# One low part of tanh for all of q, projecting loops of three steps a pass, and two ScalarE jobs moved behind the third stage's tanh

## The chip, the cores and the metric

One Trainium2 chip, all eight cores. Each core takes 8 of the 64 rows of the batch and holds all weights; the cores exchange nothing. The metric is the device time in microseconds of the slowest core. The kernel before takes 471.94 us (median of three runs, 470.07 to 472.10).

## What is computed

Two layers in sequence over T = 64 time steps, each with a residual, on x of shape (64, 64, 512):

```python
# layer 0: GRU cell over time, state starts from cond
gi = x_t @ W_ih + b_ih;  gh = h @ W_hh + b_hh          # 512 -> 3 * 512
r = sigmoid(i_r + h_r);  z = sigmoid(i_z + h_z);  n = tanh(i_n + r * h_n)
h = (1 - z) * n + z * h;  x_t = x_t + h
# layer 1: coupled oscillators, one Runge-Kutta step of order 4 a time step
d(q, p) = (q - q**3 / 3 - p + drive + tanh(q) @ coupling.T + bias, EPSILON * (q + ALPHA - BETA * p))
# four stages with drive = x_t; then q, p clipped to +-20; x_t = x_t + q
```

Both recurrences run in float32 accuracy. The kernel gets that from float16 matmuls by splitting each operand in a high part and a low part.

## The kernel before, in words

A core keeps everything in SBUF, features on the 128 partitions (K = 4 blocks of 128 for the 512 features) and B = 8 batch rows on the free axis, so a state is 128x32. For each operand v there is `hi` = v rounded to float16 and `lo` = the rest. One product needs two passes over the weights: the low weights against the moving columns that hold the high part, and the high weights against columns that hold both.

**Prologue.** SyncE loads x (four chunks of 16 steps), the weights and the biases. ScalarE and VectorE split the weights (L433 to L440, L572 to L587). TensorE projects the first chunk of x (L355 to L364, L379 to L386) and makes the first gates (L389 to L404).

**A time step t.** Layer 1 of step t and layer 0 of step t + 1 (called u in the code) run interleaved. TensorE's order is written out in `step()` (L407 to L414): `coupling`, gate r, `coupling`, gate n, `coupling`, gate z, `coupling`. Here `coupling()` (L319 to L337) is one Runge-Kutta stage's product with tanh(q): 16 matmuls with low weights and 16 with high weights, in halves by input block (`half0`, `half1`) and by output half. `gate()` is 32 matmuls with W_hh. In `coupling()` TensorE waits on one counter, `th_parts`, four times a stage: for 1 and 2 before the low weights' matmuls of `half0` and `half1`, for 3 before the high weights' matmuls of `half0`, for 4 before those of `half1`. VectorE counts it up: `tanh_hi` of half 0, `tanh_hi` of half 1, `tanh_lo` of half 0, `tanh_lo` of half 1.

**A stage on the other engines.** VectorE sums each half's products out of PSUM (`stage_end`, a reduce, L689 to L695), ScalarE takes tanh of each half into its own PSUM bank (`tanh`, L469 to L472, banks `ps_th[0]` and `ps_th[1]`, 128x16 in each) and then the square (L474). VectorE makes the two high parts (`tanh_hi`, L649 to L652) and the two low parts (`tanh_lo`, L654 to L657) in float16. Then come `stage_part`, the sums of the gate whose matmuls have just ended, and `stage_rest`, and the next pair of reduces. Between stage 3 of step t and stage 0 of step t + 1 TensorE has no gate left to do. In that place z's tanh, `new_h_part` (L638), `new_h` and `drive` lie on VectorE between the reduces and the `tanh_hi`.

**The input projection.** Each chunk of 16 steps of x has to be multiplied with W_ih before its steps begin. From chunk 1 on this is done in M3 = 12 pieces (`project`, L366 to L377, 8 matmuls into `ps_gi`), one behind each of 12 consecutive steps. ScalarE takes each piece's low sums (`store_gi_low`, L448, in stage 0) and VectorE stores the piece (`store_gi`, L589, in stage 1). ScalarE also scales x for the chunk ahead (`scale_x`, L442 to L446) in four steps of each chunk (t mod 16 = 4 to 7, behind r's tanh in stage 1).

**What sets the order.** VectorE, ScalarE and GpSimd run code that Python unrolled over all 64 steps, each in the order written (L766 to L843, L514 to L553, L898 to L935), held together by semaphores. TensorE alone runs loops: a `Fori` of plain steps, then a `Fori` of 12 steps with `project(c, m)`, for each of the chunks 1 to 3, then the last 16 steps less one (L417 to L429). The plain ones are steps 0 to 2, 15 to 18, 31 to 34 and 47 to 62, the projecting ones 3 to 14, 19 to 30 and 35 to 46. m is a register, so each matmul of `project` finds its weights through a register.

```python
            for c in range(1, CHUNKS):
                first_piece = next(t for t in range(T) if piece_of(t) == [c * M3])
                with nc.tensor.Fori(at, first_piece):
                    step()
                with nc.tensor.Fori(0, M3) as m:
                    step()
                    project(c, m)
                at = first_piece + M3
            with nc.tensor.Fori(at, T - 1):
                step()
```

ScalarE's stage 1 ends with `gate_tanh(u, r_tanh, ...)` (L538) and `scale_x` (L540), ahead of stage 2's tanh. VectorE reads r_tanh in `gate_n_reset` (L631 to L636), between the two reduces of stage 2, and waits for it there by name in step 0 only.

Of the kernel before, what the change touches and what calls it, by code (L numbers as in the profile page):

```python
# [9 lines left out]
ALU = mybir.AluOpType  # L10
# [55 lines left out]
def gru_rk4_kernel(nc, x_in, cond_in, wih_in, whh_in, cpl_in, bih_in, bhh_in, bias_in, out):  # L66
# [21 lines left out]
    with ExitStack() as ctx:  # L88
# [61 lines left out]
        ps_th = [bank("ps_th0"), bank("ps_th1")]  # L150
# [77 lines left out]

        def half_of(w, i):

            return w[:, i // 2, i % 2 * (N3 // 2):(i % 2 + 1) * (N3 // 2)]


        first_banks = [ps_th[0][:, :], ps_th[1][:, :], ps_gi[:, :]] + [ps_chain[:, i * 512:(i + 1) * 512] for i in (1, 0, 2)]
# [60 lines left out]
        def _(pe):  # L295
# [23 lines left out]
            def coupling():  # L319
# [11 lines left out]
                pe.wait_ge(th_parts, 3)  # L331
                coupling_blocks(hi, half0, 0)
                pe.wait_ge(th_parts, 4)
                pe.sem_inc(th_parts, -4)
# [83 lines left out]
            for c in range(1, CHUNKS):  # L418
                first_piece = next(t for t in range(T) if piece_of(t) == [c * M3])
                with nc.tensor.Fori(at, first_piece):  # L420
                    step()
                with nc.tensor.Fori(0, M3) as m:
                    step()
                    project(c, m)
# [7 lines left out]
        def _(act):  # L432
# [36 lines left out]
            def tanh(t, s, a):  # L469
                i = 4 * t + s  # L470
                act.wait_ge(q_ready[a], i) if i else act.wait_ge(q_loaded, 2)
                nc.scalar.activation(ps_th[a][:, 0:HB], stage_input(s)[:, cols(a)], ACT.Tanh, scale=1 / UNIT).then_inc(th_ready[a], 1)  # L472
# [41 lines left out]
            for t in range(T):  # L514
# [23 lines left out]
                if u < T:  # L538
                    gate_tanh(u, r_tanh, r_sum, r_sum_ready, r_ready, 0.5)
                for c, k in half_x_block_of(t):  # L540
                    scale_x(c, k)

                stage_begins(t, 2)
                if u < T:
                    times(b_term[:, 1, :], y[:, 1, :], B_Y1, b_term_ready[1])
                    times(b_term[:, 2, :], q[:, 2, :], B_Q2, b_term_ready[2])
                times(q_third[:, 1, :], q[:, 2, :], 2.0 / 3, q_third_ready)

# [9 lines left out]
        def _(dve):  # L558
# [72 lines left out]
            def gate_n_reset(u):  # L631

                if u == 0:
                    dve.wait_ge(r_ready, 1)
# [14 lines left out]
            def tanh_hi(t, s, a):  # L649
                dve.wait_ge(th_ready[a], 4 * t + s + 1)  # L650
                nc.vector.tensor_scalar(th16[:, blocks(a), TH_HI], by_block(ps_th[a][:, 0:HB]), TH_SCALE[s], None,  # L651
                                        op0=ALU.mult).then_inc(th_parts, 1)  # L652

            def tanh_lo(t, s, a):  # L654
                dve.wait_ge(th_parts, a + 1)
                fma(th16[:, blocks(a), TH_LO], by_block(ps_th[a][:, 0:HB]), TH_SCALE[s], th16[:, blocks(a), TH_HI], th_parts,
                    ALU.subtract)  # L657
# [85 lines left out]
            tanh_lo(0, 0, 0)  # L743
            tanh_lo(0, 0, 1)
# [21 lines left out]
            for t in range(T):  # L766
# [5 lines left out]
                if t > 0:  # L772
                    tanh_hi(t, 0, 1)
                    clip_q(t)
                    tanh_lo(t, 0, 0)
                    tanh_lo(t, 0, 1)
# [199 lines left out]
```

## Time and profile before

| | |
|---|---|
| median of three runs | 471.94 us |
| the profiled execution | 471.25 us |
| its span, slowest core | 469.4 us, other cores 466.8 to 468.9 |
| outside the span | 1.85 us |
| TensorE matmul, busy | 414.9 us (88%), 14720 instructions |
| TensorE weight load, busy | 399.5 us (85%), 14720 instructions |
| VectorE, busy | 414.8 us (88%), 3274 instructions |
| ScalarE, busy | 299.3 us (64%), 1759 instructions |
| GpSimd, busy | 292.2 us (62%), 1220 instructions |
| granted TensorE clock, mean | 0.978; 1.00 in the steps looked at |

A busy share is a union of instructions that overlap, so it doesn't tell how near an engine is to its limit. The profile lists groups of instructions, waits between engines, the chain that ended last, and instructions in order of time. "L313" is line 313 of the kernel. A tile is named by the program: `ps_th` is what tanh writes, `th` its float16 parts, `ps_chain` the products of a stage, `q_raw` the state behind stage 3.

### The profile page before, as it was taken

What the parts mean: (1) busy time and instruction counts of PE and PEld (TensorE: products, weight loads), DVE (VectorE), ACT (ScalarE), POOL (GpSimd) and SP (SyncE); (2) the same over time, 40 slices, a digit from 0 to 9 for tenths busy, and PEclk for the clock granted to TensorE, in tenths of its full rate; (3) what the DMA queues carried; (4) which work ended last, traced back from release to release, by engine and by line L of the source; (5) the groups of instructions that cost most, each with busy time, mean ns of one, the idle gap of its engine ahead of it and who ended that gap; (6) DMA issues with size and microseconds to landing.
All of it is one profiled execution on the core that took longest, in us unless ns stands there. A gap on an engine that the chain in (4) does not pass through costs nothing.

```text
span 469.4 us, 37440 instructions; the slowest of 8 cores (466.8 to 469.4 us)
## 1 busy us (share of the span) xinstructions
PE 414.9 (88%) x14720; PEld 399.5 (85%) x14720; DVE 414.8 (88%) x3274; ACT 299.3 (64%) x1759; POOL 292.2 (62%) x1220
## 2 busy tenths in 40 slices
PE   0838899999998999999999899999999998888985
PEld 0727899999998989999998889999989898888984
DVE  0799989999989998998999998989989999999996
ACT  2795666666666666666666666766666666666663
POOL 0106676666666766666666766666666766666763
PEclk9977999999999999999999999999999999999996
DMA  7980000000000000000000000000000000000000
GB/s 121 318 279 5 1 10 1 1 7 1 8 0 9 2 3 7 1 6 2 6 1 4 6 3 8 0 7 1 6 1 3 7 1 7 1 6 1 7 1 8
DMA packets 6407, 10.18 MB, mean 22 GB/s; under 512 B 1216, under 2 KB 3264, under 8 KB 6336
## 3 DMA queue, kind: packets, MB, share of 16 engines
q1 hardware_dynamic: 6336, 9.47, 7.4%
q14 instruction: 56, 0.46, 0.3%
q8 instruction: 15, 0.25, 0.2%
HBM read 8.42 MB, written 1.05 MB: 20 GB/s over the span
## 4 chain that ended last, share of the span: by engine, by line
PE 46%; DVE 32%; issue 5%; POOL 4%; ACT 4%; DVEq 0%; POOLq 0%
PE ps_chain L313 28%; PE ps_n L300 9%; PE ps_rz L300 9%; DVE th L651 5%; DVE q L695 4%; DVE th L561 4%; ACT z_tanh L463 3%; DVE z_part L565 3%; DVE b_raw L561 2%; DVE ps_chain L561 2%; DVE q_raw L695 2%; DVE part L565 1%; DVE e L561 1%; DVE z_sum L561 1%; DVE z_low L561 1%
## 5 line engine op out<-in xcount | busy, mean ns | idle before, releaser
L313 PE MATMUL ps_chain<-th,cpl_lo 128*128 128x32 f16 x4096 | 143.8, 177 | 31.6 <-DVE th L651 20.3
L313 PEld LDWEIGHTS ps_chain<-th,cpl_lo 128*128 128x128 f16 x4096 | 121.9, 96 | 40.3 <-DVE th L651 30.7
L313 PE MATMUL ps_chain<-th,cpl_hi 128*128 128x40 f16 x4096 | 143.3, 180 | 0.0
L313 PEld LDWEIGHTS ps_chain<-th,cpl_hi 128*128 128x128 f16 x4096 | 121.7, 96 | 0.0
L472 ACT ACTIVATE ps_th<-q 128x16 f32<-128x16 f32 x384 | 63.0, 183 | 75.6 <-DVE q L695 72.0
L695 DVE TENSOR_REDUCE q<-ps_chain 128x16 f32<-128x48 f32 x384 | 69.2, 205 | 21.9 <-PE ps_chain L313 18.1
L651 DVE TENSOR_SCALAR th<-ps_th 128x16 f16<-128x16 f32 x512 | 81.9, 174 | 4.7 <-ACT ps_th L472 0.6
L300 PE MATMUL ps_rz<-h,whh_lo 128*128 128x32 f16 x2032 | 71.2, 177 | 5.2 <-DVE gi L568 3.2
L300 PE MATMUL ps_rz<-h,whh_hi 128*128 128x40 f16 x2032 | 71.6, 179 | 0.2
L561 DVE SCALAR_TENSOR_TENSOR th<-ps_th,th 128x16 f16<-128x16 f32 x512 | 71.3, 170 | 0.0
L300 PEld LDWEIGHTS ps_rz<-h,whh_lo 128*128 128x128 f16 x2032 | 60.7, 96 | 5.6 <-DVE gi L568 3.4
L300 PEld LDWEIGHTS ps_rz<-h,whh_hi 128*128 128x128 f16 x2032 | 60.6, 96 | 0.4 <-issue 0.4
L852 POOL TENSOR_TENSOR y<-q,b 128x32 f32<-128x32 f32 x64 | 18.7, 292 | 61.3 <-DVE q L662 61.3
L849 POOL TENSOR_TENSOR b_sum<-b_sum,b_term 128x32 f32<-128x32 f32 x126 | 32.4, 257 | 24.9 <-ACT b_term L484 19.9
L476 ACT ACTIVATE sq<-q 128x32 f32<-128x32 f32 x192 | 40.9, 213 | 0.0
L561 DVE SCALAR_TENSOR_TENSOR ps_chain<-part,given 128x32 f32<-128x32 f32 x192 | 40.0, 209 | 0.1
L484 ACT ACTIVATE y_kappa<-y 128x32 f32<-128x32 f32 x128 | 29.0, 226 | 17.5 <-POOL y L852 12.4
L852 POOL TENSOR_TENSOR y<-q,b_next 128x32 f32<-128x32 f32 x128 | 32.2, 252 | 11.1 <-DVE q L695 10.4
L300 PE MATMUL ps_n<-h,whh_lo 128*128 128x32 f16 x1024 | 36.4, 177 | 1.3 <-DVE whh_lo L561 1.3
L300 PE MATMUL ps_n<-h,whh_hi 128*128 128x40 f16 x1024 | 36.5, 180 | 0.0
L565 DVE SCALAR_TENSOR_TENSOR part<-sq,q 128x32 f32<-128x32 f32 x192 | 36.4, 189 | 0.0
L695 DVE TENSOR_REDUCE q_raw<-ps_chain 128x16 f32<-128x48 f32 x128 | 26.1, 204 | 7.9 <-PE ps_chain L313 0.8
(99 smaller groups left out, 939.6 us busy)
## 6 DMA issues: line engine op xcount, KB each, us to landing
wih_raw<-wih_in SPq DMA_DIRECT2D x8, 384.0 KB, 10.6
whh_raw<-whh_in SPq DMA_DIRECT2D x8, 384.0 KB, 12.4
x<-x_in SPq DMA_DIRECT2D x4, 256.0 KB, 12.9
cpl_raw<-cpl_in SPq DMA_DIRECT2D x4, 256.0 KB, 14.6
out<-x SPq DMA_DIRECT2D x16, 64.0 KB, 1.6
h<-cond_in SPq DMA_DIRECT2D x1, 16.0 KB, 10.2
bih<-bih_in SPq DMA_DIRECT2D x1, 6.0 KB, 8.5
bhh<-bhh_in SPq DMA_DIRECT2D x1, 6.0 KB, 8.3
```

The source lines that it names most:

```text
L300: return nc.tensor.matmul(ps[:, i * W16:(i + 1) * W16 - start], weights[:, k, w_cols:w_cols + P], v16[:, k, start:W16], start=first, stop= ...
L313: mm = nc.tensor.matmul(th_sums(out_half)[:, groups, i * B:(i + 1) * B], weights[:, k, m * P:(m + 1) * P], th16[:, k, moving].rearrange("p ...
L463: nc.scalar.activation(dst[:, :], src[:, :], ACT.Tanh, scale=scale).then_inc(done, 1)
L472: nc.scalar.activation(ps_th[a][:, 0:HB], stage_input(s)[:, cols(a)], ACT.Tanh, scale=1 / UNIT).then_inc(th_ready[a], 1)
L476: nc.scalar.activation(sq[:, :], stage_input(s), ACT.Square, scale=1 / UNIT).then_inc(sq_ready, 1)
L484: nc.scalar.activation(dst, src, ACT.Copy, scale=factor).then_inc(done, 1)
L561: nc.vector.scalar_tensor_tensor(out=dst, in0=a, scalar=c, in1=add, op0=ALU.mult, op1=op1).then_inc(done, 1)
L565: nc.vector.scalar_tensor_tensor(out=dst, in0=a, scalar=c, in1=factor, op0=ALU.add, op1=ALU.mult).then_inc(done, 1)
L651: nc.vector.tensor_scalar(th16[:, blocks(a), TH_HI], by_block(ps_th[a][:, 0:HB]), TH_SCALE[s], None, op0=ALU.mult).then_inc(th_parts, 1)
L695: nc.vector.tensor_reduce(dst, to_sum(a), axis=mybir.AxisListType.X, op=ALU.add).then_inc(q_ready[a], 1)
L849: nc.gpsimd.tensor_tensor(dst, a, b_, ALU.add).then_inc(done, 1)
L852: nc.gpsimd.tensor_tensor(dst, a, b_, ALU.subtract).then_inc(done, 1)
```

## The change

Four edits:

- `tanh_lo` is one VectorE instruction for both halves (128x32, reading both PSUM banks, which are now one tensor of two banks). TensorE's counter goes to 3 instead of 4, and the high weights' matmuls wait once, for 3.
- TensorE's projecting loops make three steps and three pieces a pass, four passes a chunk, with piece 3 * j + i. The first loop of plain steps (0 to 2) is written out.
- ScalarE takes r's tanh behind stage 2's tanh and square, ahead of `b_term`; `scale_x` goes behind stage 2's `q_third`.
- VectorE waits for r's tanh in `gate_n_reset` in every step.

```diff
--- before.py
+++ after.py
@@ -147,7 +147,7 @@
         ps_chain = bank("ps_chain", 3)
         ps_rz, ps_n = bank("ps_rz"), bank("ps_n")
         ps_gi = bank("ps_gi")
-        ps_th = [bank("ps_th0"), bank("ps_th1")]
+        ps_th = bank("ps_th", 2)
 
 
         cond_loaded, biases_loaded, stored = sem("cond_loaded"), sem("biases_loaded"), sem("stored")
@@ -226,12 +226,19 @@
             chunk, m = divmod(t + M3 + 1, CHUNK)
             return [chunk * M3 + m] if m < M3 and chunk < CHUNKS else []
 
+        def th_cols(a):
+
+            return ps_th[:, a * 512:a * 512 + HB]
+
+        def by_half_block(ap):
+            return ap.rearrange("p (a k) b -> p a k b", a=2)
+
         def half_of(w, i):
 
             return w[:, i // 2, i % 2 * (N3 // 2):(i % 2 + 1) * (N3 // 2)]
 
 
-        first_banks = [ps_th[0][:, :], ps_th[1][:, :], ps_gi[:, :]] + [ps_chain[:, i * 512:(i + 1) * 512] for i in (1, 0, 2)]
+        first_banks = [ps_th[:, 0:512], ps_th[:, 512:1024], ps_gi[:, :]] + [ps_chain[:, i * 512:(i + 1) * 512] for i in (1, 0, 2)]
 
         def gi_bank(g):
             return first_banks[g // 2] if g < M3 else ps_gi[:, :]
@@ -329,9 +336,8 @@
                 coupling_blocks(lo, half1, 0)
                 coupling_blocks(lo, half1, 1)
                 pe.wait_ge(th_parts, 3)
+                pe.sem_inc(th_parts, -3)
                 coupling_blocks(hi, half0, 0)
-                pe.wait_ge(th_parts, 4)
-                pe.sem_inc(th_parts, -4)
                 coupling_blocks(hi, half1, 0, last=True).then_inc(rk_done[0], 1)
                 coupling_blocks(hi, half0, 1)
                 coupling_blocks(hi, half1, 1, last=True).then_inc(rk_done[1], 1)
@@ -417,11 +423,16 @@
             at = 0
             for c in range(1, CHUNKS):
                 first_piece = next(t for t in range(T) if piece_of(t) == [c * M3])
-                with nc.tensor.Fori(at, first_piece):
-                    step()
-                with nc.tensor.Fori(0, M3) as m:
-                    step()
-                    project(c, m)
+                if at == 0:
+                    for _ in range(first_piece):
+                        step()
+                else:
+                    with nc.tensor.Fori(at, first_piece):
+                        step()
+                with nc.tensor.Fori(0, M3 // 3) as j:
+                    for i in range(3):
+                        step()
+                        project(c, 3 * j + i)
                 at = first_piece + M3
             with nc.tensor.Fori(at, T - 1):
                 step()
@@ -469,7 +480,7 @@
             def tanh(t, s, a):
                 i = 4 * t + s
                 act.wait_ge(q_ready[a], i) if i else act.wait_ge(q_loaded, 2)
-                nc.scalar.activation(ps_th[a][:, 0:HB], stage_input(s)[:, cols(a)], ACT.Tanh, scale=1 / UNIT).then_inc(th_ready[a], 1)
+                nc.scalar.activation(th_cols(a), stage_input(s)[:, cols(a)], ACT.Tanh, scale=1 / UNIT).then_inc(th_ready[a], 1)
 
             def square(s):
 
@@ -535,16 +546,15 @@
                 times(y_kappa[:, 1, :], y[:, 1, :], KAPPA, y_kappa_ready[1])
                 act.wait_ge(q_step_e_ready, t + 1)
                 times(q_third[:, 0, :], q_step_e[:, :], 1.0 / 3, q_third_ready)
+
+                stage_begins(t, 2)
                 if u < T:
                     gate_tanh(u, r_tanh, r_sum, r_sum_ready, r_ready, 0.5)
-                for c, k in half_x_block_of(t):
-                    scale_x(c, k)
-
-                stage_begins(t, 2)
-                if u < T:
                     times(b_term[:, 1, :], y[:, 1, :], B_Y1, b_term_ready[1])
                     times(b_term[:, 2, :], q[:, 2, :], B_Q2, b_term_ready[2])
                 times(q_third[:, 1, :], q[:, 2, :], 2.0 / 3, q_third_ready)
+                for c, k in half_x_block_of(t):
+                    scale_x(c, k)
 
                 stage_begins(t, 3)
                 if u < T:
@@ -630,8 +640,7 @@
 
             def gate_n_reset(u):
 
-                if u == 0:
-                    dve.wait_ge(r_ready, 1)
+                dve.wait_ge(r_ready, u + 1)
                 dve.wait_ge(n_hidden_ready, u + 1)
                 add_times(n_reset[:, :], r_tanh[:, :], 1.0, n_hidden[:, :], n_reset_ready)
 
@@ -648,13 +657,14 @@
 
             def tanh_hi(t, s, a):
                 dve.wait_ge(th_ready[a], 4 * t + s + 1)
-                nc.vector.tensor_scalar(th16[:, blocks(a), TH_HI], by_block(ps_th[a][:, 0:HB]), TH_SCALE[s], None,
+                nc.vector.tensor_scalar(th16[:, blocks(a), TH_HI], by_block(th_cols(a)), TH_SCALE[s], None,
                                         op0=ALU.mult).then_inc(th_parts, 1)
 
-            def tanh_lo(t, s, a):
-                dve.wait_ge(th_parts, a + 1)
-                fma(th16[:, blocks(a), TH_LO], by_block(ps_th[a][:, 0:HB]), TH_SCALE[s], th16[:, blocks(a), TH_HI], th_parts,
-                    ALU.subtract)
+            def tanh_lo(s):
+
+                dve.wait_ge(th_parts, 2)
+                both = ps_th[:, :].rearrange("p (a c) -> p a c", a=2)[:, :, 0:HB].rearrange("p a (k b) -> p a k b", b=B)
+                fma(by_half_block(th16[:, :, TH_LO]), both, TH_SCALE[s], by_half_block(th16[:, :, TH_HI]), th_parts, ALU.subtract)
 
             def clip_q(t):
 
@@ -740,8 +750,7 @@
                     store_gi(g)
             tanh_hi(0, 0, 0)
             tanh_hi(0, 0, 1)
-            tanh_lo(0, 0, 0)
-            tanh_lo(0, 0, 1)
+            tanh_lo(0)
             def split_coupling(k):
                 dve.wait_ge(cpl_hi_ready, k + 1)
                 fma(cpl_lo[:, k, :], cpl_raw[:, k, :], CPL_SCALE, cpl_hi[:, k, :], cpl_lo_ready, ALU.subtract)
@@ -772,8 +781,7 @@
                 if t > 0:
                     tanh_hi(t, 0, 1)
                     clip_q(t)
-                    tanh_lo(t, 0, 0)
-                    tanh_lo(t, 0, 1)
+                    tanh_lo(0)
                 own_e(t)
                 cube(t)
                 stage_rest(t, 0)
@@ -785,8 +793,7 @@
 
                 tanh_hi(t, 1, 0)
                 tanh_hi(t, 1, 1)
-                tanh_lo(t, 1, 0)
-                tanh_lo(t, 1, 1)
+                tanh_lo(1)
                 stage_part(t, 1)
                 if u % CHUNK == 0:
                     for g in piece_of(t - 1):
@@ -807,8 +814,7 @@
 
                 tanh_hi(t, 2, 0)
                 tanh_hi(t, 2, 1)
-                tanh_lo(t, 2, 0)
-                tanh_lo(t, 2, 1)
+                tanh_lo(2)
                 stage_part(t, 2)
                 if u < T:
                     gate_n_low(u)
@@ -827,8 +833,7 @@
                 if u < T:
                     end_b(t)
                 tanh_hi(t, 3, 1)
-                tanh_lo(t, 3, 0)
-                tanh_lo(t, 3, 1)
+                tanh_lo(3)
                 stage_part(t, 3)
                 if u < T:
                     gate_z_low(u)
```

## Rows read from the trace of the kernel before

**Rows 1.** The chain that ended last, shares of the span by line.

```profile
PE ps_chain L313 28%; PE ps_n L300 9%; PE ps_rz L300 9%; DVE th L651 5%; DVE q L695 4%; DVE th L561 4%; ACT z_tanh L463 3%; DVE z_part L565 3%; DVE b_raw L561 2%; DVE ps_chain L561 2%; DVE q_raw L695 2%; DVE part L565 1%; DVE e L561 1%; DVE z_sum L561 1%; DVE z_low L561 1%
```

**Rows 2.** TensorE's waits: who for whom, us in total, times, longest.

```profile
PE ps_chain L313 <- DVE th L651: 20.3, 35, 0.7
...
PE ps_chain L313 <- DVE th L561: 7.8, 29, 0.4
```

**Rows 3.** Timeline, plain step: start us, us, engine, line, tiles, [idle before].

```profile
419.66 0.29 DVE L561 SCALAR_TENSOR_TENSOR th<-ps_th,th 128x16 f16<-128x16 f32 x2
...
419.87 0.18 DVE L565 SCALAR_TENSOR_TENSOR part<-sq,q 128x32 f32<-128x32 f32 x1
419.97 0.18 DVE L561 SCALAR_TENSOR_TENSOR z_low<-ps_rz,gi 128x32 f32<-128x32 f32 x1
...
420.74 0.47 ACT L472 ACTIVATE ps_th<-q_raw 128x16 f32<-128x16 f32 x2
...
421.01 0.17 DVE L651 TENSOR_SCALAR th<-ps_th 128x16 f16<-128x16 f32 x1
...
421.23 0.60 PE L313 MATMUL ps_chain<-th,cpl_lo 128*128 128x32 f16 x16 [0.64 <-DVE th L651]
...
427.22 0.19 ACT L472 ACTIVATE ps_th<-q_raw 128x16 f32<-128x16 f32 x1
```

**Rows 4.** Timeline, a projecting step followed by a pass's branch.

```profile
240.08 0.47 ACT L472 ACTIVATE ps_th<-q_raw 128x16 f32<-128x16 f32 x2
...
240.35 0.17 DVE L651 TENSOR_SCALAR th<-ps_th 128x16 f16<-128x16 f32 x1
...
240.44 0.10 PEld L374 LDWEIGHTS ps_gi<-x,wih_lo 128*128 x1
...
240.97 0.55 PE L313 MATMUL ps_chain<-th,cpl_lo 128*128 128x32 f16 x16 [0.28 <-DVE th L561]
...
242.07 0.32 ACT L472 ACTIVATE ps_th<-q 128x16 f32<-128x16 f32 x2 [0.47 <-DVE q L695]
...
246.89 0.48 ACT L472 ACTIVATE ps_th<-q_raw 128x16 f32<-128x16 f32 x2
```

**Rows 5.** TensorE's sequencer on L422 and L372: ns min/median/max, first and last start.

```profile
L422 PEldq COMPARE_BRANCH  x36: 76/215/225, 64.0 to 356.0; - x36
...
L372 PEldq FUSED_REGOPS  x144: 46/46/46, 62.9 to 355.6; - x144
```

**Rows 6.** Timeline, step 47: behind the last projecting step, no branch back.

```profile
355.50 0.47 ACT L472 ACTIVATE ps_th<-q_raw 128x16 f32<-128x16 f32 x2
...
362.13 0.19 ACT L472 ACTIVATE ps_th<-q_raw 128x16 f32<-128x16 f32 x1
```

**Rows 7.** Timeline of ScalarE, ahead of stage 2's tanh, in two steps.

```profile
189.00 0.39 ACT L445 ACTIVATE half_x<-x,half_bias 128x128 f32<-128x128 f32 x1
...
263.41 0.23 ACT L484 ACTIVATE q_third<-q_step_e 128x32 f32<-128x32 f32 x1 [0.39 <-POOL q_step_e L849]
263.54 0.21 ACT L463 ACTIVATE r_tanh<-r_sum 128x32 f32<-128x32 f32 x1
263.66 0.27 ACT L472 ACTIVATE ps_th<-q 128x16 f32<-128x16 f32 x2
```

**Rows 8.** Timeline, the end of stage 2 in the projecting step.

```profile
244.94 0.25 POOL L849 TENSOR_TENSOR q_sum<-q_third 128x32 f32<-128x32 f32 x1
...
245.16 0.18 DVE L565 SCALAR_TENSOR_TENSOR n_reset<-r_tanh,n_hidden 128x32 f32<-128x32 f32 x1
...
245.38 0.18 DVE L561 SCALAR_TENSOR_TENSOR given<-y,q_sum 128x32 f32<-128x32 f32 x1
```

**Rows 9.** DMA by queue: the whole span, then 139 to 146 us (packets, MB, share).

```profile
q8 instruction: 15, 0.25, 0.2%
...
q8 instruction: 2, 0.03, 1.8%
```

**Rows 10.** Timeline of TensorE, the group with the one long stall.

```profile
61.85 0.82 PE L300 MATMUL ps_rz<-h,whh_hi 128*128 128x40 f16 x16
```

## The prediction, made before the changed kernel was run

> **What bounds the kernel now.** I read the chain that ended last first, then TensorE's waits, then the timeline of one plain and one projecting step, and last the sequencer's own instructions. In the chain, to be read by line, the coupling matmuls (L313) hold 28% and the gates (L300) 18%; VectorE's lines share most of the rest [rows 1]. So both engines take turns: inside a step TensorE issues its 14 groups of 16 matmuls back to back, and between stage 3 and the next stage 0, where no gate is left, it stands idle until VectorE has tanh's high part.
>
> TensorE's waits show that this idle time has two kinds [rows 2]: 35 waits on L651 (`tanh_hi`), up to 0.7 us, and 29 on L561 (`tanh_lo`), 0.27 each. The second kind is odd, because stage 0's first matmuls need only the high part of half 0. A wait is put down to the last thing that the profile saw, so there something else held TensorE. The timelines tell what.
>
> In a plain step [rows 3] the high part is made at 421.01, ends at 421.18, and TensorE starts at 421.23. The wait is real. The step, from one stage 0 tanh to the next, takes 427.22 - 420.74 = 6.48 us. A branch at the end of the pass lies inside that idle 0.64 and costs nothing.
>
> In a projecting step [rows 4] the high part starts at 240.35 and ends at 240.52, and the last weights of `project` are loaded from 240.44 to 240.54. TensorE could start at 240.58 to 240.61 (0.06 behind the high part, as in the plain step, and 0.03 from load to matmul), and it starts at 240.97. Between them lies the loop's end: a compare and branch of 215 ns median [rows 5], with a register operation ahead of it and one behind it. The step takes 246.89 - 240.08 = 6.81 us, 0.33 more than the plain one. Step 47 comes behind the last projecting step, where the branch isn't taken (76 ns, the smallest in rows 5). It takes 362.13 - 355.50 = 6.63 [rows 6].
>
> **Part 1, three steps a pass.** Of the 36 ends of a pass, 33 branch back, 11 in each of three loops. With four passes a loop 9 are left, so 24 steps lose the branch. What each gains is bounded from both sides. Above: TensorE's start moves from 240.97 to 240.61, 0.36. Below: 0.18, down to step 47's length, which still has the untaken branch. With the branch gone TensorE meets the high part as in a plain step, so the next thing that is late is the plain step's own chain, reduce, tanh, high part, and VectorE's work in stage 0. I take the plain step's 6.48, and 0.05 for storing a piece on VectorE in stage 1: 6.53, a gain of 0.28. 24 x 0.28 = 6.7 us, with ends of 24 x 0.18 = 4.3 and 24 x 0.36 = 8.6.
>
> The first loop, written out, gains nothing: its branches lie in the idle 0.64. The 9 steps behind a branch keep their length.
>
> The program gets longer. By the code TensorE's has some 3,900 instructions (about 455 a plain step, 480 a projecting one), and they came in 15 packets on its queue [rows 9], about 260 instructions each. TensorE ran over 29,400 of them, so the loops' code was fetched once and kept. Three steps a pass make about 15 packets more. Of the 15 one went with a long stall: a group of 16 matmuls took 0.82 [rows 10] where such groups take 0.55 [rows 4]. I add one such stall, 0.3 us, and allow up to 1.5.
>
> **Part 2, one low part.** It looks like a saved VectorE instruction in each of 256 stages, and it is nearly none. In stage 3 [rows 3] the two low parts start at 419.66 and, with 0.29 for both and 0.17 for one, at 419.78. The second already waits for the high part of half 1. The merged one needs both high parts, so it starts at 419.78 too, and the slot ahead of it stays empty. What follows then starts 0.09 behind it if its width costs nothing (419.87 - 419.78), and 0.10 to 0.11 if it costs what a 128x32 instruction does (419.97 - 419.87). That delay is on the path: `stage_part`, z's sums, z's tanh, h and the next high part follow each other on VectorE. I take 0.015 in the 54 steps in which TensorE starts on the high part (63 less the 9 behind a branch): +0.8. The ends are 0 and 0.04 a step (+2.2); a gain is excluded by the start at 419.78. TensorE's single wait for 3 is met before its high weights' group, half a stage later, except in stage 0, where it is close; that is inside the 0.04.
>
> **Part 3, ScalarE's two moves.** In a plain step with x to split ScalarE runs q_third at 263.41, r's tanh at 263.54, stage 2's tanh at 263.66 with no idle time [rows 7]. Without r's tanh it starts 0.12 sooner. The steps 1 to 3, 16 to 19 and 32 to 35 are of this kind; TensorE has gate n to do meanwhile, which hides part of the 0.12, so I take 0.07 in eleven steps, -0.8. In the 12 steps of `scale_x` it holds ScalarE from 189.00 to 189.39 just ahead of that tanh [rows 7], while TensorE still has gate n to do: 0.03 each, -0.4. Together -1.2, with ends of 0 and -2.4.
>
> Behind the tanh both are covered. r's tanh delays `b_term` and q_third by one slot, 0.12. Through GpSimd's sums that reaches q_sum, which ends at 245.19 and is read at 245.38 [rows 8], 0.07 to spare. VectorE's new wait in `gate_n_reset` has the second reduce, `given` and the next `tanh_hi` queued behind it; r's tanh would end near 244.3, and n_reset runs at 245.16 [rows 8]. `scale_x` falls into the idle time ahead of stage 3's tanh. If that cover goes, each late 0.1 costs up to 6 us over 63 steps.
>
> **The sum**: -6.7 + 0.3 + 0.8 - 1.2 = -6.8 us. The profiled execution took 471.25 (span 469.4 and 1.85 around it), 0.7 below the median of 471.94. Against the profile that is 464.5, against the median 465.1. I forecast 465.0.
>
> **The rivals.**
>
> *Next limit sooner (466 to 468.5, taken at 467.4).* The projecting steps fall only to step 47's 6.63 [rows 6], because VectorE stores a piece in stage 1 and GpSimd's chain starts at the clip. Then part 1 gives 4.3. For it: VectorE is busy for 88%. Against it: step 47 still contains a register operation and an untaken branch.
>
> *Register arithmetic (about 470.5).* The piece is now 3 * j + i. Each high weights' load of `project` has a register operation of 46 ns ahead of it [rows 5], and TensorE has no slack there: the last load ends at 240.54, the high part is ready at 240.58. One more operation of about 0.04 for each of the four pairs makes 0.16, two 0.32, in all 36 steps. That takes 24 x 0.13 + 12 x 0.16 = 5.0 of the gain with one, all of it with two. The change then would not do what it says, and the time stays within 0.5%. Against it: the index can be folded into a constant and one register.
>
> *The loop body no longer stays on the engine (slower, about 478).* In the trace a body of one step, under two packets of code, is run 11 times in a row with no packet fetched [rows 9]. A body of three projecting steps has about 1,440 instructions, more than five packets, and no row shows one so long. If its beginning has been overwritten when the branch goes back, TensorE stands still for a fetch at each of the 9 branches. Two packets took 1.8% of 16 engines over 7 us [rows 9], so 1.0 us each, and with the request ahead and perhaps a second block I take 1 to 2.5 us. It decides from 6.8 / 9 = 0.76 us a branch. At 2.5 the change costs 22.5 - 6.8 = +15.7, at 1.0 it costs +2.2; I take 1.5, +6.7: 478. Against it: the trace shows code that stays in place, and nothing that limits it to one step's length.
>
> The Trainium skill ("Runtime: NRT & Kernel Launch", section Instruction fetch mechanics) gives this rival its rule: a taken branch whose target lies outside a window of two pages forces a fetch. By that rule all 9 branches would miss. The same section gives TensorE an instruction memory of 128 KiB in blocks of 16 KiB; by that figure eight blocks would be kept, the body would fit, and the rival would cost nothing. The traced bodies fit both.
>
> **Chances.** Forecast 0.60, next limit sooner 0.16, register arithmetic 0.10, body refetched 0.14. The measurement tells a change from none from about 0.5% on, that is 2.4 us. Faster: the first two, 0.76. Same: the third, 0.10. Slower: the fourth, 0.14. The low end takes part 1 near its upper end and part 3's more: 471.6 (between profile and median) - 8.6 - 2.0 + 0.8 = 461.8. The high end reaches into register arithmetic, 470.8, and leaves out the refetched body and the rest of that case.
>
> **What would show it.** Right: 24 waits on L561 gone from TensorE's list, 9 left; projecting steps inside a pass at 6.5 to 6.55 and those behind a branch at 6.8; 30 packets on queue 8; the merged low part starting 0.21 behind the high part of half 1, with `part` 0.10 to 0.11 behind it; r's tanh at no cost to n_reset. Wrong: more packets than 30 and TensorE idle for over 1 us at each branch (the body is refetched); more register operations than 8 a piece; `given` in stage 2 late behind q_sum; or plain steps of the last loop, which only parts 2 and 3 touch, off 6.48 by more than 0.04.

## The result, and the profile after

The changed kernel takes 480.83 us (median of four runs, 479.93 to 481.78), against 471.44 for the kernel before on the same chip. The ratio is 1.0203, with a 95% interval of 1.0183 to 1.0223: slower by 9.6 us by the ratio, where 465.0 us (6.4 less than 471.44) was forecast, and outside the range of 461.8 to 470.8. The profiled execution took 480.40 us, its span is 478.6.

TensorE's waits, who for whom (us in total, times, longest), to be read beside [rows 2]:

```profile
PE ps_chain L320 <- DVE th L660: 21.7, 38, 0.9
...
PE ps_chain L320 <- issue: 3.2, 8, 0.9
...
PE ps_chain L320 <- DVE th L571: 0.3, 1, 0.3
```

Of the 64 waits of both kinds 39 are left, 25 fewer, where 24 branches were to go. That only one is still put down to `tanh_lo`, and not those of the nine steps behind a branch, comes with the merged low part: the kernel with that part alone, which keeps all 33 branches, has 59 waits on `tanh_hi`. So a wait's name doesn't tell a branch here, the number of waits does. What is new is "issue", idle time in which TensorE waited for nothing that the profile shows. The 38 waits on `tanh_hi` now hold 0.57 each.

The timeline of ScalarE, three steps inside and behind a pass, gives their lengths as [rows 4] did:

```profile
113.16 0.19 ACT L483 ACTIVATE ps_th<-q_raw 128x16 f32<-128x16 f32 x1
...
119.85 0.19 ACT L483 ACTIVATE ps_th<-q_raw 128x16 f32<-128x16 f32 x1
...
126.68 0.19 ACT L483 ACTIVATE ps_th<-q_raw 128x16 f32<-128x16 f32 x1
```

The step inside a pass takes 6.69 and the one behind a branch 6.83. Before, both took about 6.8. So a step without a branch ahead of it is still the shorter one. But the plain steps, which have no projection, are longer too. This is one of them, to be read beside [rows 3]:

```profile
426.74 0.17 DVE L660 TENSOR_SCALAR th<-ps_th 128x16 f16<-128x16 f32 x1
...
426.79 0.55 PE L320 MATMUL ps_chain<-th,cpl_lo 128*128 128x32 f16 x16
...
426.95 0.19 DVE L571 SCALAR_TENSOR_TENSOR th<-ps_th,th 128x32 f16<-128x32 f32 x1
427.06 0.18 DVE L575 SCALAR_TENSOR_TENSOR part<-sq,q 128x32 f32<-128x32 f32 x1
427.16 0.18 DVE L571 SCALAR_TENSOR_TENSOR z_low<-ps_rz,gi 128x32 f32<-128x32 f32 x1
...
427.26 0.25 POOL L857 TENSOR_TENSOR h_minus_n<-h,n_gate 128x32 f32<-128x32 f32 x1
427.27 0.30 DVE L571 SCALAR_TENSOR_TENSOR ps_chain<-part,given 128x32 f32<-128x32 f32 x1
427.29 0.55 PE L320 MATMUL ps_chain<-th,cpl_hi 128*128 128x40 f16 x16
427.49 0.18 DVE L571 SCALAR_TENSOR_TENSOR z_sum<-ps_rz,z_low 128x32 f32<-128x32 f32 x1
...
427.99 0.50 ACT L483 ACTIVATE ps_th<-q_raw 128x16 f32<-128x16 f32 x2
...
428.52 0.60 PE L320 MATMUL ps_chain<-th,cpl_lo 128*128 128x32 f16 x16 [0.68 <-DVE th L660]
...
429.07 0.30 PE L320 MATMUL ps_chain<-th,cpl_hi 128*128 128x40 f16 x6
...
434.69 0.19 ACT L483 ACTIVATE ps_th<-q_raw 128x16 f32<-128x16 f32 x1
```

The reader is to see four things. The step is 434.69 - 427.99 = 6.70 us, 0.2 more than in [rows 3]. The merged low part starts 0.21 behind the high part, and `part` 0.11 behind that, both as predicted. TensorE's high weights' group starts 0.50 behind the low weights' (427.29 - 426.79), where 0.40 is its pace, and in stage 0 0.55 behind (429.07 - 428.52), where the kernel before has 0.45 (421.68 - 421.23). And stage 3's rest, the instruction `stage_rest` (`ps_chain<-part,given`), takes 0.30, with GpSimd's h_minus_n starting 0.01 ahead of it. In the kernel before, in the step of [rows 3], it is the rest that starts first:

```profile
420.08 0.20 DVE L561 SCALAR_TENSOR_TENSOR ps_chain<-part,given 128x32 f32<-128x32 f32 x1
420.11 0.28 POOL L852 TENSOR_TENSOR h_minus_n<-h,n_gate 128x32 f32<-128x32 f32 x1
...
421.68 0.47 PE L313 MATMUL ps_chain<-th,cpl_hi 128*128 128x40 f16 x12
```

Two groups by line, tile and form over the last plain steps, before (window 365 to 459) and after (370 to 465), show it in the mean (count, busy us, mean ns). Before:

```profile
L561 DVE SCALAR_TENSOR_TENSOR ps_chain<-part,given 128x32 f32<-128x32 f32 x43 | 8.6, 200 | 0.0
L852 POOL TENSOR_TENSOR h_minus_n<-h,n_gate 128x32 f32<-128x32 f32 x14 | 4.0, 282 | 1.1
```

After:

```profile
L571 DVE SCALAR_TENSOR_TENSOR ps_chain<-part,given 128x32 f32<-128x32 f32 x43 | 10.8, 252 | 0.0
...
L857 POOL TENSOR_TENSOR h_minus_n<-h,n_gate 128x32 f32<-128x32 f32 x14 | 3.5, 252 | 1.1
```

GpSimd's h_minus_n is shorter by 30 ns, and VectorE's rest longer by 52. That mean is over stages 1 to 3, though, and by stage the rest takes 0.20, 0.27 and 0.29 us (medians). So in stage 2 it is stretched too, there behind GpSimd's `b_sum`, which starts 0.04 ahead of it:

```profile
425.53 0.58 POOL L854 TENSOR_TENSOR b_sum<-b_sum,b_term 128x32 f32<-128x32 f32 x2 [0.42 <-ACT b_term L495]
...
425.57 0.27 DVE L571 SCALAR_TENSOR_TENSOR ps_chain<-part,given 128x32 f32<-128x32 f32 x1
```

The experiments tell what each of the two costs. The DMA queue of TensorE's code has the packets that were forecast, beside [rows 9]:

```profile
q8 instruction: 30, 0.49, 0.4%
```

### The profile page after: what moved, and what is told of

Same layout as the page of the kernel before. It is cut to its first block, busy times and chain, and to the rows that moved or that the text cites. A ratio compares the mean times of both kernels' runs of the same rounds, so it can differ in the third digit from the quotient of the medians.

```text
span 478.6 us, 37168 instructions; the slowest of 8 cores (475.3 to 478.6 us)
## 1 busy us (share of the span) xinstructions
PE 424.3 (89%) x14720; PEld 406.8 (85%) x14720; DVE 422.8 (88%) x3018; ACT 303.4 (63%) x1759; POOL 291.2 (61%) x1220
## 4 chain that ended last, share of the span: by engine, by line
PE 43%; DVE 14%; issue 4%; ACT 1%; DVEq 0%; POOL 0%; POOLq 0%
PE ps_chain L320 25%; PE ps_rz L307 9%; PE ps_n L307 7%; DVE th L660 2%; PE ps_gi L378 2%; DVE q L705 1%; DVE ps_chain L571 1%; DVE th L571 1%; ACT z_tanh L474 1%; DVE n_reset L575 1%; DVE z_part L575 1%; DVE b_raw L571 1%; PE ps_gi L380 1%; DVE part L575 1%; DVE q_raw L705 1%
## 5 line engine op out<-in xcount | busy, mean ns | idle before, releaser
L320 PE MATMUL ps_chain<-th,cpl_lo 128*128 128x32 f16 x4096 | 145.8, 177 | 28.6 <-DVE th L660 21.7
L320 PEld LDWEIGHTS ps_chain<-th,cpl_lo 128*128 128x128 f16 x4096 | 123.4, 96 | 36.8 <-DVE th L660 28.3
L483 ACT ACTIVATE ps_th<-q 128x16 f32<-128x16 f32 x384 | 64.9, 187 | 71.2 <-DVE q L705 64.5
L660 DVE TENSOR_SCALAR th<-ps_th 128x16 f16<-128x16 f32 x512 | 83.1, 173 | 3.6 <-issue 0.4
L857 POOL TENSOR_TENSOR y<-q,b 128x32 f32<-128x32 f32 x64 | 17.2, 269 | 70.8 <-DVE q L672 70.8
L571 DVE SCALAR_TENSOR_TENSOR th<-ps_th,th 128x32 f16<-128x32 f32 x256 | 49.0, 191 | 6.6
L571 DVE SCALAR_TENSOR_TENSOR ps_chain<-part,given 128x32 f32<-128x32 f32 x192 | 47.8, 249 | 0.1
L575 DVE SCALAR_TENSOR_TENSOR part<-sq,q 128x32 f32<-128x32 f32 x192 | 35.0, 182 | 0.0
```

The lines of the kernel that those rows point to most:

```text
L320: mm = nc.tensor.matmul(th_sums(out_half)[:, groups, i * B:(i + 1) * B], weights[:, k, m * P:(m + 1) * P], th16[:, k, moving].rearrange("p ...
L483: nc.scalar.activation(th_cols(a), stage_input(s)[:, cols(a)], ACT.Tanh, scale=1 / UNIT).then_inc(th_ready[a], 1)
L571: nc.vector.scalar_tensor_tensor(out=dst, in0=a, scalar=c, in1=add, op0=ALU.mult, op1=op1).then_inc(done, 1)
L575: nc.vector.scalar_tensor_tensor(out=dst, in0=a, scalar=c, in1=factor, op0=ALU.add, op1=ALU.mult).then_inc(done, 1)
L857: nc.gpsimd.tensor_tensor(dst, a, b_, ALU.subtract).then_inc(done, 1)
```

## The experiments

Twelve kernels ran. The table gives each one's ratio to the kernel before (95% interval), the median length of a plain step in the last loop, of a step inside a pass other than a chunk's first, and of one behind a branch back (all from the starts of stage 0's first tanh, in us), and the packets of TensorE's code.

| kernel | ratio | plain | inside | behind branch | packets |
|---|---|---|---|---|---|
| before | 1 | 6.49 | none | 6.80 | 15 |
| changed | 1.0203 (1.0183 to 1.0223) | 6.69 | 6.69 | 6.88 | 30 |
| merged low part alone | 1.0082 (1.0065 to 1.0098) | 6.58 | none | 6.82 | 15 |
| loops alone | 0.9986 (0.9971 to 1.0001) | 6.49 | 6.50 | 6.78 | 30 |
| ScalarE's moves alone | 1.0036 (1.0022 to 1.0050) | 6.50 | none | 6.80 | 15 |
| changed, reset later | 1.0086 (1.0070 to 1.0103) | 6.62 | 6.62 | 6.83 | 30 |
| changed, two low parts | 0.9996 (0.9985 to 1.0008) | 6.50 | 6.50 | 6.83 | 30 |
| changed, spacer | 1.0130 (1.0104 to 1.0157) | 6.60 | 6.60 | 6.88 | 30 |
| changed, reset later and spacer | 1.0013 (1.0000 to 1.0025) | 6.52 | 6.53 | 6.84 | 30 |
| two steps a pass | 0.9958 (0.9942 to 0.9975) | 6.50 | 6.52 | 6.82 | 21 |
| three steps, first loop kept | 0.9981 (0.9970 to 0.9991) | 6.50 | 6.51 | 6.82 | 26 |
| merged low part alone, reset later | 1.0038 (1.0024 to 1.0052) | 6.50 | none | 6.82 | 15 |
| four steps a pass | 1.1017 (1.0998 to 1.1036) | 6.50 | 7.20 | 13.2 | 88 |
| six steps a pass | one run, 505.95 us | 6.49 | 7.44 | 13.4 | 82 |

**The three parts apart, and the reset moved.** The first kernel has only `tanh_lo` merged and the count of 3, the second only the loops, the third only the hunks of L538 to L547 and L631 to L636. The fourth is the changed kernel with

```diff
                 pe.wait_ge(th_parts, 3)
-                pe.sem_inc(th_parts, -3)
                 coupling_blocks(hi, half0, 0)
+                pe.sem_inc(th_parts, -3)
                 coupling_blocks(hi, half1, 0, last=True).then_inc(rk_done[0], 1)
```

> Only the merged low part, with TensorE's count of 3 and its reset right behind the wait; loops and ScalarE's order as before. Theory (the high weights' matmuls now start 0.15 us behind the end of the merged low part, because the reset of the counter stands between them): +0.10 us in stage 0 and +0.10 in stage 3, 0.2 x 63 = +12.6, about 484 us, plain steps at 6.69. The prediction's own step (merged low costs 0.015 a step) gives 472. Rival (r's tanh and its new wait cost the 0.2): 472 as well.

> Only the loops: three projecting steps a pass, the first three steps written out. The prediction's step gives -6.7 + 0.3, 465 us. Theory from the trace after (code that is run for the first time costs about 5 to 7 us in stalls, most of them in steps 1 to 5, 20 to 23 and 35 to 37): 469 to 472 us, plain steps of the last loop at 6.49, steps inside a pass near 6.5.

> Only r's tanh and the scaling of x behind stage 2's tanh, with VectorE's wait for r's tanh in every step. The prediction's step gives -1.2, 470.3 us, steps 16 to 19 and 32 to 35 at 6.50 instead of 6.57. Rival (this part makes the 0.2 a step): 483 us, plain steps at 6.69.

> The changed kernel with the reset of the counter moved behind the four pairs of matmuls of the high weights' first half block group. Theory (the reset behind the wait holds the sequencer): most of the 0.2 a step comes back, 0.15 to 0.2 x 63 = -9 to -12 us against the changed kernel, 469 to 472 us, high weights' matmuls of stage 3 at 0.42 behind the low weights' instead of 0.50. Rival (the low part itself is too late, wherever the reset stands): still 479 to 481 us.

The merged low part alone cost 0.8%, less than half of what the theory gave it: plain steps went to 6.58, not 6.69. ScalarE's moves alone cost 0.4% and left the plain step at 6.50. Neither makes 0.2 a step, so the parts don't add: something happens only when both are in. The loops alone came out level with the kernel before, at the low edge of what the theory gave. Moving the reset gave back 1.2%, less than the theory's range (474.54 us against 469 to 472), and left 0.13 a step. So the reset was one cost and not the only one. It holds up TensorE twice a step, by 0.09 in stage 0 and by 0.09 in stage 3 (medians: the high weights' group starts 0.55 and 0.51 behind the low weights' in the changed kernel, 0.46 and 0.42 with the reset moved), and the step still loses only 0.08. The rest is taken up by the idle time ahead of stage 0: from that stage's first tanh to TensorE's first matmul it is 0.60 us with the reset moved and 0.52 with it behind the wait. This is what the theory of 0.2 a step had left out.

In the timeline with the reset moved, the high weights' group is nearly back in its place (421.94 - 421.52 = 0.42), while the long rest stays:

```profile
421.52 0.55 PE L320 MATMUL ps_chain<-th,cpl_lo 128*128 128x32 f16 x16
...
421.94 0.52 PE L320 MATMUL ps_chain<-th,cpl_hi 128*128 128x40 f16 x14
...
422.00 0.25 POOL L857 TENSOR_TENSOR h_minus_n<-h,n_gate 128x32 f32<-128x32 f32 x1
422.01 0.29 DVE L571 SCALAR_TENSOR_TENSOR ps_chain<-part,given 128x32 f32<-128x32 f32 x1
422.22 0.18 DVE L571 SCALAR_TENSOR_TENSOR z_sum<-ps_rz,z_low 128x32 f32<-128x32 f32 x1
```

Over all 63 stages of this kind I set the rest's length against which of the two starts first:

| kernel | GpSimd first | rest then | VectorE first | rest then, h_minus_n then |
|---|---|---|---|---|
| before | 1 | 215 ns | 62, by 23 ns | 199, 283 ns |
| changed | 55, by 20 ns | 290 ns | 8, by 12 ns | 200, 293 ns |
| merged low alone | 1 | 232 ns | 62, by 8 ns | 200, 299 ns |
| ScalarE's moves alone | 16, by 5 ns | 200 ns | 47, by 2 ns | 200, 304 ns |
| changed, reset later | 55, by 18 ns | 287 ns | 8, by 16 ns | 200, 290 ns |

The merged low part alone takes 15 ns of the 23, ScalarE's moves alone 21, and at 5 ns on the wrong side the rest is still short (0.20 us). That made the second theory: a race between two engines that the change turns round by some 40 ns.

**The race put to the test.** One kernel puts the two low parts back and keeps the rest of the change, one delays h_minus_n by a memset of one column, one combines that with the later reset:

```diff
                     nc.gpsimd.tensor_scalar(b[:, :], b_raw[:, :], B_MIN * UNIT, B_MAX * UNIT, op0=ALU.max, op1=ALU.min).then_inc(b_ready, 1)
+                    nc.gpsimd.memset(spacer[:, :], 0.0)
                     h_less_n(u)
```

> The changed kernel with the two low parts back (the loops and ScalarE's order of the change stay, the counter goes to 4 again). Theory (the merged low part brings the 0.2 a step, half through the reset behind the wait, half by letting GpSimd's h_minus_n start ahead of stage 3's rest): plain steps of the last loop at 6.50 instead of 6.69, about 11 us less than the changed kernel, 469 to 471 us, rest 0.20 us long. Rival (the new wait for r's tanh alone brings the collision): plain steps at 6.6, 475 us.

> The changed kernel with a memset of one column (some 0.1 us) on GpSimd ahead of h_minus_n; nothing is left out. Theory (in stage 3 h_minus_n starts 0.02 ahead of VectorE's rest and stretches it from 0.20 to 0.29, on the path to the next step): rest at 0.20 again, plain steps 6.69 to about 6.60, 55 x 0.09 = -5 us against the changed kernel, 475 to 477 us. Rival (the long rest comes from PSUM, TensorE's high weights' matmuls start beside it): no change or +0.5, 480 to 482 us, rest still 0.29.

> The changed kernel with the reset moved behind the first high weights' matmuls and the memset ahead of h_minus_n. Theory: both costs gone, plain steps at 6.51, -6 - 5 us against the changed kernel, 469 to 471 us; what is left of the change is then its loops and ScalarE's moves. Rival (the two share one cost): 474 us, as with the reset alone.

The memset adds work to GpSimd and makes the kernel 0.7% faster (1.0130 after 1.0203; its 478.24 us lie 1.2 above the range given). The plain step falls by the 0.09 that was forecast. In its timeline VectorE starts first again, by 0.02, and takes 0.20:

```profile
426.61 0.10 POOL L939 MEMSET spacer<- 128x1 f32 x1
...
426.65 0.20 DVE L572 SCALAR_TENSOR_TENSOR ps_chain<-part,given 128x32 f32<-128x32 f32 x1
426.66 0.51 PE L321 MATMUL ps_chain<-th,cpl_hi 128*128 128x40 f16 x14
426.67 0.29 POOL L858 TENSOR_TENSOR h_minus_n<-h,n_gate 128x32 f32<-128x32 f32 x1
426.76 0.19 DVE L572 SCALAR_TENSOR_TENSOR z_sum<-ps_rz,z_low 128x32 f32<-128x32 f32 x1
```

The rival, that TensorE's matmuls at PSUM stretch the rest, is refuted in the same rows: TensorE's group starts 0.01 behind the rest here and 0.02 behind it in the changed kernel, and here the rest is short. The Trainium skill ("SBUF — State Buffer", section Who interferes with whom) has the rule: a VectorE instruction with two inputs in SBUF contends with a GpSimd instruction that reads SBUF, and the one that starts first holds the shared ports while the other waits. The rest reads `part` and `given`, h_minus_n reads h and n_gate, and the runs agree in the direction: the one that starts second is the longer one. Its stretch is small against the other's length, 0.09 us behind an instruction of 0.25 that began 0.02 earlier, and 0.03 to 0.05 the other way round.

The stretched rest of stage 2 is another matter. It is in every kernel with ScalarE's moves (0.27 to 0.29 us, also in those with a step of 6.50), so it costs at most the 0.01 between 6.49 and 6.50. The same stretch is paid in stage 3 and not in stage 2.

The same memset is worth 0.7% again beside the later reset (1.0013 after 1.0086), and two low parts bring the changed kernel level with the one before. Both times lie just above their ranges (471.87 and 471.34 against 469 to 471), while their steps are as forecast. With both mended the step is 6.52, and with two low parts 6.50: the two costs are separate, 0.09 and 0.08. What is left of the 0.20 is 0.03 (6.52 against 6.49), for the merged instruction and the new wait together. It lies within the 0 to 0.04 that the prediction gave part 2.

**The loops: what new code costs.** Three kernels change the number of steps a pass and nothing else; one keeps three steps and leaves the first plain steps in their loop.

```diff
-                with nc.tensor.Fori(0, M3) as m:
-                    step()
-                    project(c, m)
+                with nc.tensor.Fori(0, M3 // 2) as j:
+                    for i in range(2):
+                        step()
+                        project(c, 2 * j + i)
```

> The kernel before with projecting loops of two steps a pass (six passes a chunk), the first loop not written out, nothing else changed. Theory (a lost branch gives 0.29 us, code run for the first time costs: 15 more packets cost 5.5 us in the three-step kernel): 18 x 0.29 = -5.2, 5.6 x 5.5 / 15 = +2.1, together -3.1, 467 to 468.5 us, 20 to 21 packets. Rival (the stalls belong to the written-out first steps or to a body of over 1,000 instructions, not to new code as such): -5 us, 465.5 us.

> The kernel before with projecting loops of three steps a pass, the first three plain steps left in their loop. Theory (writing them out saves no exposed branch and only adds some 910 instructions that are run for the first time): 26 or 27 packets, steps 1 to 3 back from 20.9 to 19.9 us in all, so about 1 us less than with them written out, 469 us. Rival (it is free, as the prediction had it): equal to the loops alone, 470 us.

> Two passes of six projecting steps a chunk, nothing else changed; some 2,870 instructions a pass, eleven packets' worth. Theory (code stays on TensorE's side up to a limit of eight packets, as a page of the skill has it): each branch back finds its target gone, so about 11 more packets for each of the three chunks beyond the 15 + 3 x 9.4 = 43 that new code needs, near 75, and a stall of over 1 us behind the branch. Rival (no limit at this length): about 43 packets.

> Three passes of four projecting steps a chunk, nothing else changed; some 1,910 instructions a pass, seven and a half packets' worth, so eight or nine blocks. Theory (branches save 27 x 0.29 = 7.8, new code costs 17 more packets' worth, 6.2 us): -1.6, about 470 us, if the body stays; 32 or 33 packets. If the limit is eight blocks some chunk's body is fetched again: over 40 packets and 475 us or more.

Two steps a pass are the fastest kernel of the study, 469.63 us, 0.4% below the kernel before. The step inside a pass falls as in the others, by 0.27. The gain, 2.0 us by the ratio, is smaller than the theory's 3.1, and the time is 1.1 us above the range given. Leaving the first loop alone brought the packets to 26 and steps 1 to 3 back to 19.7 us, but the total (0.9981) can't be told from the loops alone (0.9986): for the whole time this run is inconclusive.

In the loops alone the cost of code that is run for the first time shows as "issue". TensorE's waits from 50 to 360 us:

```profile
PE ps_chain L313 <- DVE th L656: 6.0, 10, 0.6
PE ps_chain L313 <- issue: 2.8, 5, 0.8
PE ps_chain L313 <- DVE th L566: 1.9, 7, 0.3
```

and in step 5, the weight loads' timeline, one such stall of 1.02 us in the middle of a group:

```profile
73.97 0.17 PEld L313 LDWEIGHTS ps_chain<-th,cpl_hi 128*128 128x128 f16 x4
75.16 0.38 PEld L313 LDWEIGHTS ps_chain<-th,cpl_hi 128*128 128x128 f16 x12 [1.02 <-issue]
```

Step by step, against the kernel before: the 18 steps inside later passes save 4.1 us in all (0.23 each; by medians of these same steps 6.79 to 6.50). Steps 1 to 3 cost 0.9, the first steps behind a first pass 0.7, and the six inside a first pass take 43.6 us where six of 6.50 would be 39.0, of which the kernel before already had 0.7 beyond six of 6.79. Together 5.5 us for 15 more packets, 0.37 each. This is one profiled execution of each kernel. By the ratios new code costs 6.3 us for 15 packets, 3 for the 6 of two steps a pass and 6.1 for the 11 with the first loop kept (24, 18 and 24 branches at 0.28 or 0.29 less what was gained), 0.4 to 0.55 each, so the price per packet is rough. Most of the longer stalls end 1.1 to 1.9 us ahead of the next packet. That fits a crossing from one block of code to the next, but no row shows the crossing, nor what TensorE waits for there.

Four steps a pass settle how long a body may be. TensorE behind the branch back of the first pass:

```profile
83.13 0.22 PE L374 MATMUL ps_gi<-x,wih_lo 128*128 128x128 f16 x1
86.74 0.59 PE L313 MATMUL ps_chain<-th,cpl_lo 128*128 128x32 f16 x16 [3.39 <-issue]
...
88.12 0.29 PE L300 MATMUL ps_rz<-h,whh_hi 128*128 128x40 f16 x4
89.90 0.56 PE L300 MATMUL ps_rz<-h,whh_hi 128*128 128x40 f16 x12 [1.49 <-issue]
```

its packets and granted clock, in 40 slices, and two stretches ahead of the pause and behind it (the granted clock is the third number from the end, 1.00 for 2.4 GHz and 0.50 for 1.2 GHz):

```profile
PEclk9959998796999999699699899989989999999997
...
q8 instruction: 88, 1.44, 1.2%
...
77.00:83.00 6.00, 5.76 (x206) 5.38 (x202) 5.28 (x45) 3.69 (x24) 4.03 (x17) 1.00 0.02 5
90.00:95.00 5.00, 5.00 (x170) 5.00 (x170) 3.76 (x28) 2.44 (x14) 2.04 (x8) 0.50 0.02 3
```

A body of about 1,910 instructions is fetched anew in every pass: 88 packets, 13.2 us for a step behind a branch instead of 6.8 (10.5 to 15.2 over its six), and after the idle time the granted clock is down to 0.50. Six steps a pass, with three branches back, have 82 packets (near 75 were expected) and 13.4 us. Three steps, about 1,440 instructions, are kept. The theory's signs for the case of a refetch were right. Its "475 us or more" holds in letter, but it reckoned with some 4 us and the kernel lost 48.

**The merged low part without the reset behind its wait.**

> The kernel before with the merged low part and the reset behind the first high weights' matmuls, nothing else. Theory: the merged low part by itself is worth nothing either way, plain steps of the last loop 6.49 to 6.51, 471 to 472.5 us. The prediction's 0.015 a step gives 472.2. Rival (the wait for both halves costs too, apart from the reset): plain steps at 6.55 or more, 474 us.

The plain step is 6.50, so the merged instruction by itself is nearly neutral, as the prediction had it, and the reset made the 0.08 between 6.50 and 6.58. The total is 472.18 us beside 470.69 on its chip, 1.8 us more by the ratio. A step longer by 0.01 makes 0.6 of them; where the rest comes from isn't shown.

## Why the prediction was wrong, step by step

- *Part 2, the step that failed first.* "TensorE's single wait for 3 is met before its high weights' group, half a stage later, except in stage 0, where it is close; that is inside the 0.04." In stage 3 it is met late too. By itself that delays the group by only 0.01 in stage 0 and 0.02 in stage 3 (0.46 and 0.42 with the reset moved, against 0.45 and 0.40), but I didn't look at the reset of the counter, which the diff puts between this wait and the group. It takes 51 ns on the sequencer:

```profile
L339 PEldq EVENT_SEMAPHORE  x256: 51/51/51, 36.5 to 474.4; - x128
```

  With it TensorE starts 0.15 behind the end of the low part, without it 0.06. Price: 0.08 a step of the 0.2. The bound of 0.04 a step was given without a row for it.
- *Part 2, the follow-up.* I counted what is queued behind the merged instruction on VectorE, and not who races with it. Moved by 15 ns in part 2 and by 21 in part 3 (from the start of n_reset to that of `given` it is 0.24 instead of 0.22), stage 3's rest comes behind h_minus_n and takes 0.29. The timeline of before had both rows, at 420.08 and 420.11, and the rule of the Trainium skill quoted above would have pointed to them. Price: 0.09 a step. Each part alone stays on the good side, and so the sum of the parts measured alone, 0.8 + 0.4 - 0.1 = 1.1%, is half of the change's 2.0%.
- *Part 1, the branches: right.* 24 steps were to gain 0.28. The loops alone took the step inside a pass from 6.79 to 6.50. In the changed kernel the register arithmetic didn't grow (144 register operations ahead of the high weights' loads, as in [rows 5]), and the body stayed in place, so these two rivals fell. The sign given for the branches, "24 waits on L561 gone from TensorE's list, 9 left", was miscounted: there were 29, and 9 left would be 20 gone.
- *Part 1, the new code: mis-sized.* "I add one such stall, 0.3 us, and allow up to 1.5." It was about 5.5 us. I had found one such stall among the 15 packets of before and took it that 15 more would bring one more. The new ones fall largely into steps in which TensorE issues back to back; why nearly all of before's went without a stall isn't shown.
- *Part 3: -1.2 predicted, no gain measured.* In steps 16, 18, 32 and 33 TensorE's group of stage 2 is no longer 0.07 late, but stage 3's high weights' group now starts 0.06 late (0.46 behind the low weights' instead of 0.40): 6.56 in all, against 6.57. The step that failed is "r's tanh at no cost to n_reset". The delay of one slot was followed to the reader of q_sum, and not to the instruction that runs beside it. In step 18 of the kernel before:

```profile
163.22 0.25 POOL L849 TENSOR_TENSOR q_sum<-q_third 128x32 f32<-128x32 f32 x1
...
163.33 0.18 DVE L565 SCALAR_TENSOR_TENSOR n_reset<-r_tanh,n_hidden 128x32 f32<-128x32 f32 x1
```

  and with ScalarE's moves alone:

```profile
162.08 0.25 POOL L847 TENSOR_TENSOR q_sum<-q_third 128x32 f32<-128x32 f32 x1
162.11 0.27 DVE L564 SCALAR_TENSOR_TENSOR n_reset<-r_tanh,n_hidden 128x32 f32<-128x32 f32 x1
```

  q_sum starts 0.03 ahead of n_reset instead of 0.11, and n_reset takes 0.27 instead of 0.18. That is so in ten of the eleven steps in which the gain was forecast, and in none before. In the last loop n_reset, 0.10 behind q_sum, takes 0.20. It looks like the same contention of VectorE and GpSimd, but no run takes it away, so that it ate the gain is argued from these rows and not shown. The last loop's step went from 6.49 to 6.50. The plain steps explain 0.3 of the 1.7 us that part 3 cost; the rest is open.
- *The side.* The forecast's rival on the slower side was the refetched body, at 478 us. The kernel did get slower, but not by that rival, so its price near the measured time is luck. The sign that did tell was the last one named: plain steps of the last loop off 6.48 by more than 0.04 (6.69). In the changed kernel: 54 steps x 0.2 and 9 x 0.08 are 11.5, the branches 24 x -0.29 = -7.0, the new code 5.5, together 10.0 against a measured 9.2 between the spans.

## What to carry to other kernels

Where an engine's sequencer takes a semaphore operation between a wait and the first instruction that the wait is for, that operation is paid when the wait is met late (here 0.09 us at the group and 0.08 a step); put it behind work that is already issued. Where a VectorE instruction with two SBUF inputs and a GpSimd instruction that reads SBUF start within some 20 ns of each other, shifts of 15 and 21 ns together were worth 0.09 us a step here, on the path that leads to the next step, and nothing measurable off it. So look at the neighbours on both engines before calling a shift small, and test combined parts combined. Unrolling TensorE's loop pays per branch and costs once per new piece of code, and it falls off a cliff when the body no longer stays: of the unrollings here two steps a pass was best by a narrow margin (-0.4%), three about even (-0.1 to -0.2%), four 10% slower.

## What the runs showed of the hardware that was not expected

- VectorE's 128x32 instruction with two SBUF inputs takes 0.20 us when it starts first and 0.29 when a GpSimd instruction started 0.02 ahead of it (0.27 at 0.04 ahead); then GpSimd takes 0.25 instead of 0.28 to 0.30. A memset of one column in GpSimd's queue, 0.10 us of work, saved 0.7% of the kernel, some 3.4 us.
- TensorE keeps a loop body of about 1,440 instructions and doesn't keep one of about 1,910. The Trainium skill ("Runtime: NRT & Kernel Launch", section Instruction fetch mechanics) states 128 KiB and 2,048 instructions for TensorE, and elsewhere in the section a window of two pages. The runs refute the window of two pages for TensorE, since three steps are more than five pages and aren't fetched again. The four-step body lies under 2,048 instructions and isn't kept either. Its seven and a half blocks of 16 KiB (an estimate, with 256 instructions a block as that section has it) can touch nine if they begin inside one, which would go with eight blocks in all; no run shows this. Where between 1,440 and 1,910 the limit lies wasn't measured.
- When the body doesn't fit, a branch back costs about 6.4 us (13.2 against 6.8): in the case shown TensorE stands still for 3.4 and then 1.5 us, and its matmuls run at a granted clock of 0.50 (1.2 GHz) from 90 to 95 us, behind these pauses.
